# Idle bf16 products in four of TensorE's waiting stretches, in a four-layer transformer kernel

**Profile.** The page is one execution under the profiler, slowest core; times in us unless marked ns, Lnnn a source line. Parts: engine busy times, 40 slices in busy tenths (PEclk is TensorE's granted clock), DMA queues, the critical chain, the costliest instruction groups (busy, mean ns, idle before and its releaser), DMA issues.

```text
span 744.9 us, 16575 instructions; the slowest of 8 cores (717.8 to 744.9 us)
## 1 busy us (share of the span) xinstructions
PE 640.2 (86%) x6983; PEld 430.3 (58%) x6986; DVE 399.4 (54%) x772; ACT 318.1 (43%) x962; POOL 79.3 (11%) x110
## 2 busy tenths in 40 slices
PE   6479989999999899998979999779985959967748
PEld 3246656333646567766656776658962237746537
DVE  2688725444523656565378879552344454423733
ACT  2246644212324756554288676322221513422431
POOL 1511110000001010001000101000005003310100
PEclk9779996999888888888799999979985558976978
DMA  8789306000303000000300000060030040040000
GB/s 190 181 209 265 114 1 227 0 1 0 96 0 49 10 3 1 2 2 2 50 7 3 3 1 3 3 226 1 1 139 0 1 128 4 4 172 2 1 1 4
DMA packets 34793, 39.16 MB, mean 53 GB/s; under 512 B 14240, under 2 KB 32416, under 8 KB 33824
## 3 DMA queue, kind: packets, MB, share of 16 engines
q1 hardware_dynamic: 34720, 38.11, 18.3%
HBM read 31.22 MB, written 4.78 MB: 48 GB/s over the span
## 4 chain that ended last, share of the span: by engine, by line
PE 74%; DVE 12%; ACT 5%; issue 4%; DMA 3%; SPq 0%; POOL 0%; DVEq 0%; ACTq 0%
PE ps L1321 7%; PE ps L1350 6%; PE ps L1121 5%; PE ps L1305 4%; PE ps L1133 4%; PE ps L1122 4%; PE ps L1361 4%; PE ps L330 3%; PE ps L1998 2%; PE ps L774 2%; PE ps L1332 2%; PE ps L1649 2%; PE ps L306 2%; DVE arena L1441 2%; PE ps L1628 2%
## 5 line engine op out<-in xcount | busy, mean ns | idle before, releaser
L1423 DVE TENSOR_REDUCE negmax<-ps 128x4 f32<-128x1024 f32 (+1 forms) x64 | 69.5, 1087 | 57.4 <-PE ps L1321 57.3
L1397 ACT ACTIVATE prob<-ps,negmax 128x256 f32<-128x256 f32 (+1 forms) x176 | 76.7, 457 | 29.9 <-DVE negmax L1423 29.8
L1160 DVE TENSOR_TENSOR prob<-prob,ps 128x512 f32<-128x512 f32 (+1 forms) x36 | 22.6, 628 | 58.8 <-ACT prob L1150 58.6
L1150 ACT ACTIVATE prob<-ps 128x512 f32<-128x512 f32 (+1 forms) x36 | 19.8, 550 | 79.5 <-PE ps L1085 53.0
L831 DVE TENSOR_REDUCE km<-ps 128x2 f32<-128x512 f32 x64 | 41.2, 685 | 10.3 <-PE ps L734 8.9
L1121 PE MATMUL ps<-hT,mA 128*128 128x512 f32 (+1 forms) x88 | 40.4, 545 | 0.7 <-DVE km L1060 0.5
L1397 ACT ACTIVATE km<-ps,negmax 128x256 f32<-128x256 f32 (+1 forms) x80 | 34.9, 461 | 12.9 <-DVE negmax L1423 12.9
L1468 POOL COPY probT<-rsum 128x1024 f32<-128x1024 f32 x16 | 16.6, 1040 | 222.5 <-DVE rsum L1455 222.5
L1133 PE MATMUL ps<-prob,mA 128*128 128x512 f32 (+1 forms) x88 | 38.3, 534 | 2.2 <-DVE prob L1165 1.8
L1321 PE MATMUL ps<-q_all,q_st 64*128 64x256 f32 (+1 forms) x256 | 35.3, 399 | 4.0 <-ACT km L1397 1.5
L1122 PE MATMUL ps<-hT,mA 128*128 128x512 f32 (+1 forms) x88 | 38.2, 519 | 0.0
(11 more groups left out here) (367 smaller groups left out, 1293.1 us busy)
## 6 DMA issues: line engine op xcount, KB each, us to landing
arena<-in_e SPq DMA_DIRECT2D x2, 4096.0 KB, 15.9
arena<-qkscratch SPq DMA_DIRECT2D x16, 256.0 KB, 5.0
qkscratch<-arena SPq DMA_DIRECT2D x16, 192.0 KB, 4.7
mA<-in_m SPq DMA_DIRECT2D x1, 3072.0 KB, 11.4
w<-in_w SPq DMA_DIRECT2D x1, 2240.0 KB, 18.6
mA<-v_all SPq DMA_DIRECT2D x32, 64.0 KB, 2.1
w<-in_relv SPq DMA_DIRECT2D x1, 2048.0 KB, 8.5
mA<-in_m SPq DMA_DIRECT2D x1, 1920.0 KB, 11.9
```

Of the source, the lines that this page charges most:

```text
L1160: nc.vector.tensor_tensor(a, g_sb[:, n % 2, 0:wide_], ps[:, M.gate_bank(n), 0:wide_], ALU.mult).then_inc(M.mixed, 1)
L1397: last = nc.scalar.activation(A.probs(u)[:, nk * i:nk * i + nk], ps[:, 2 * (u % 2) + p, :].rearrange("p (s k) -> p s k", s=2)[:, s, 0:nk], ...
L1423: nc.vector.tensor_reduce(negmax[:, u % 2, :], s, X, ALU.max, negate=True).then_inc(A.maxed.sem, 1)
```

**Timings so far.**

- time, median of 2 runs: 746.81 us (746.65 to 746.97)
- the profiled execution: 746.65 us, span 744.9 us on the slowest core (core 6)
- spans of the cores: 717.8 to 744.9 us
- mean granted TensorE clock: 0.854 on core 6, 0.902 on core 4
- PE, DVE, ACT busy: 640.2, 399.4, 318.1 us
- chain that ended last: PE 74%, DVE 12%, ACT 5%, issue 4%, DMA 3%

**Computes.**

```python
# layer 0 attention: 16 heads of 8, rotary, softmax, output projection
attn_w = softmax((q @ k.T) * scale);  out = einsum('bsd,ed->bse', attn_w @ v, Wo) + bo
# layer 0 feed-forward: 8 experts, top 2, capacity, 2 shared experts
scores = softmax(x @ gate_w.T);  topk_w, topk_idx = top_k(scores, 2)
y = einsum('neh,ne->nh', (silu(g) * u) @ we_down, comb) + shared
# layer 1 feed-forward: 16 experts, top 1, capacity; tokens gathered by one-hot products
mask = one_hot(argmax(logits), 16);  ranks = cumsum(mask, axis=0) - 1
# layer 3 feed-forward block: RMS norm, 16-head attention, RMS norm, 8 experts, top 2
h = rmsnorm(x, ln1_w) -> qkv -> rope -> attention -> wo;  h2 = rmsnorm(x2, ln2_w) -> router -> experts
```

**Change tried.** Products of the bf16 identity with itself, 512 columns each, are written to a PSUM bank that nothing reads at that time. Three go in each of the last three steps of layer 0's attention; one in each step of layer 0's second norm; twelve before and eight after the ranks in layer 1's router; two in each step of the three norms of layer 3's feed-forward part, with six before the last of these norms and fourteen after its logits.

```diff
+        def heat(bank, n):
+
+            for _ in range(n):
+                nc.tensor.matmul(ps[:, bank, :].rearrange("p (k n) -> p k n", n=P), identb[:, :],
+                                 identb[:, :].unsqueeze(1).broadcast_to([P, 4, P]), start=True, stop=True)
+
+        def heated_norm_pe(pe, k, src, wait_src, bank, times=1, has_mean=True):
+            n = Norm(k, src, has_mean)
+            norm_center(pe, n, wait_src)
+            if has_mean:
+                heat(bank, times)
+            norm_vary(pe, n)
+            heat(bank, times)
+            norm_widen(pe, n)
+            heat(bank, times)
@@ the loop of a0_pe
                 if n % 4 == 3 and -1 <= n < PAIRS - 1:
                     a0_turn_maxima(pe, (n + 1) // 4)
+                if n > PAIRS + 1:
+                    heat(0, 3)
                 if n >= 6 and n % 4 == 2:
                     a0_turn_sums(pe, (n - 6) // 4)
@@ l0_ffn_pe
-            norm_pe(pe, 1, xT, x_ready(1))
+            heated_norm_pe(pe, 1, xT, x_ready(1), 5)
@@ l1_ffn_pe
             mm.then_inc(f1["turned"], 1)
+            heat(7, 12)
             ranks_pe(pe, E1, r1["chosen"], r1["ranked"])
+            heat(7, 8)
             pe.wait_ge(f1["tokens"], 1)
@@ l3_ffn_pe
-            norm_pe(pe, 10, xT, x_ready(7))
-            norm_pe(pe, 11, h1T, None, has_mean=False)
+            heated_norm_pe(pe, 10, xT, x_ready(7), 1, 2)
+            heated_norm_pe(pe, 11, h1T, None, 1, 2, has_mean=False)
...
-            norm_pe(pe, 12, h1T, None, has_mean=False)
+            heat(7, 6)
+            heated_norm_pe(pe, 12, h1T, None, 7, 2, has_mean=False)
             logits_pe(pe, 12, E0 + E1 + E2, E3, r3["logits"])
-
+            heat(7, 14)
             weights_pe(pe, 2, QUERIES)
```

**Effect.** Run time went down by 3.8%.

| | before | changed |
|---|---|---|
| time, median | 747.53 us (12 runs, 743.02 to 793.23) | 743.27 us (14 runs, 718.65 to 794.81) |
| ratio | | 0.9622, 95% interval 0.9567 to 0.9676 |
| cores that kept a clock of 1.00 in layer 1's attention, profiled execution | 717.8 to 724.7 us | 710.9 to 716.8 us |
| cores at 0.81 there | 741.6 to 744.9 us | 732.2 and 738.4 us |

The ratio can't be read without one fact: it sets two executions of the changed kernel in which no core had the stretch at 0.81 (718.65 and 720.78 us) against executions of the kernel before that took 743 to 751 us, the time of a core with that stretch. Those 28 us are therefore mostly the stretch; what the added products give is the 5 to 8 us between like cores.

What follows compares the result with a forecast made beforehand. Around the change the kernel was taken as bound by TensorE at half clock (1.2 GHz). Layer 0 3.0, layer 1 1.5 and layer 3 6.0, together 10.5 us off 746.8, gave 736.3 us, between 728 and 744.

Steps and rivals of the forecast that it cites:

- That the clock is what is gained: Layers 0, 1 and 3: the added products do no needed work and can only pay by holding TensorE's clock; 10.5 us together.
- Layer 0, forecast 3.0 us: Logits 1.7, first expert products 2.6, last group's transposes 1.0 us back, 5.3 in all; holding through the norm given half its worth.
- Layer 1's router, forecast 1.5 us: Gathering product of 7.38 us gets about 3 back, less the push from twenty added products, the first twelve at double length.
- Layer 3, forecast 6.0 us: Feed-forward part: norms, projections, first expert products and logits regain clock, less overhang; 6.0 us entered in the sum.
- its own pieces (up to 4.5, 3 and 1, less 1): Layer 3: two norms and projections 4.5, first expert products 3, norm and logits 1; overhang in first two norms costs 1 us.
- The base, 746.8 us: Whole kernel: starting time from which 10.5 us were taken, with TensorE's stretch at 0.81 in it.
- The rival: TensorE's 0.81 stretch starts earlier as the engine works more; 70 us more adds about 16 us, ending at 752; no separate chance.

**Why the prediction missed the measured ratio and where its mechanism held.**

**The main cause.** The recorded ratio of 0.962 (about 28 us) is two things. The first is the change: the added products hold TensorE's clock through waits and give 5 to 8 us, where 10.5 were forecast. In a job with both kernels on one chip the ratio was 0.9929 (0.9889 to 0.9970), and between cores that both had the stretch described next it was 5.3 us (738.5 against 743.8 us). The rest, about 20 us, is not the change: it is a stretch from about 210 to 370 us of the span, for the most part in layer 1's attention, in which a pair of cores is granted 0.81 of full speed, and which some executions lack. Two of 14 executions of the changed kernel had it on no pair and took 718.65 and 720.78 us, while the 12 executions of the kernel before that they were set against all took 743 us or more. Run again in another job, the unchanged kernel had 3 of 19 executions without it, at 725.17 to 726.56 us. Like against like, though from two jobs, that is 719.7 against 726.4 us, the middles of each, a ratio of 0.991.

**That the clock is what is gained: right.** The forecast was that idle products can only pay by keeping the clock from falling to 1.2 GHz. With one column instead of 512 in each of the same 66 products the ratio was 0.9992 (0.9957 to 1.0026), and the clock stood at 0.50 behind layer 0's norm, in layer 1's router and in layer 3 as before. What was misread is where it falls: the forecast had it at 1.00 everywhere else, but core 6 of the kernel before was also at 0.50 from 200 to 204 us, behind two norms ahead of layer 1's attention, and so was core 0 of the changed kernel, as no products are added to those norms. The Trainium skill, page "TensorE: Matmul & The Clock Gate", section "Part 1: The HAM clock gate", says that a busy array, not a count of instructions, releases the clock; by these two kernels of equal instruction count, this chip agrees.

**Layer 0, forecast 3.0 us: the place was misjudged, the net was near.** One product a step was thought too little for the second norm and counted at half. It held: with the added products of layer 0 alone, one in each step of this norm and nine at the end of the attention before it, the clock of core 6 stayed at 1.00 from 110 to 126 us, where it had been 0.61, and the way from the attention's last scores to the first expert product took 16.7 us on seven of eight cores, where it had been 17.0 to 20.1. No run had the norm's products without the nine. The median gain of 2.2 us was then partly repaid, up to 1.4 us, before the end of layer 1's gathering, which the forecast had not reckoned with.

**Layer 1's router, forecast 1.5 us: right for these products alone, not in the whole change.** The forecast was about 3 us off the gathering, less what the twenty products push it back at half clock. With these products alone the gathering got 2.6 us shorter between medians, 4.2 against 6.8 us, and on half of the cores it began 2.4 us later behind products that ran at half clock; on the other half the clock had not fallen when they started. 1.4 us were left at its end. In the whole change less was left: from the start of layer 1's attention to the end of the gathering four of the six cores without 0.81 took 257.3 us and two 254.9 and 255.2, against 257.4 to 258.5 before.

**Layer 3, forecast 6.0 us: too large.** With these products alone the way from the output of layer 3's first attention to the end fell from a median of 64.3 us (65.5 in another trace) to 61.5, by 2.8 to 4.0 us. The forecast took each piece at half clock for half recoverable and charged 1 us for products that overhang a gap; its own pieces (up to 4.5, 3 and 1, less 1) add to 7.5, and it put 6.0 in the sum without a word on the rest. It missed that a fall put off is not a fall removed: the query projections came 3.5 us sooner, but the feed-forward block's attention behind them took 26.1 us instead of 24.1, and on core 2 its first four pairs of score products took 3.3 us instead of 2.0, at a clock of 0.57. The last experts gave 1.8 to 2.4 us.

**The base, 746.8 us with the stretch at 0.81 in it: the step that failed most.** The forecast took this stretch as a fixed part of the kernel, with a rival only for its growing. The profile before already had the evidence against that: four cores of the same program, 717.8 to 724.7 us, had none. What a rare execution without it would do to the time, about 20 us less, was a case that should have had a chance of its own, and it stood in neither the sum nor the range. The median of all executions, 743.27 us, fell inside the range of 728 to 744; the ratio did not: 0.9622 of 746.8 us is 718.6 us. So the fall past 728 us is the luck of two executions without the stretch; by the ratio of 0.9929 the added products alone would have ended at about 741.5 us, inside the range. The rival, that the stretch starts earlier and so lasts 70 us longer, for 16 us more, was seen in its first half only: with layer 0's products alone two cores went to 0.81 at 126 us instead of about 210. But they were back at 1.00 by 290 us, after 159 us of it, and took 742.5 and 741.5 us, as cores with the later stretch do (736.0 to 745.8 us with the same kernel). Whether the added products bring the early start can't be told from one pair of cores, and neither trace of the whole change shows it.

**Open.** What grants 0.81, and why it takes one pair of cores and not its neighbours, was not found. Nor is it settled whether the added products make it more frequent: 26 of 56 pairs had it with them against 29 of 76 without, and in another job 51 of 52 against 82 of 92 (39 of 48 with the products of one column). One pair with it is enough to make an execution about 20 us longer, more than the products give. Three of 12 executions of the kernel before and three of 14 of the changed one took over 760 us, with mean clocks down to 0.77 on some cores of the latter; no trace shows such an execution, and its cause is open too. The parts alone do not add up exactly to the whole, and their spans rest on four or five executions each.

**What to carry to other kernels.**

Read the granted clock of each core by stretch before costing anything: where equal cores differ by 20 us, a comparison of times mixes two populations, and a change is judged between cores that had the same clock. Idle full-width products in TensorE's waits paid here, 5 to 8 us of about 720, but count their gain to the end of the next stages: part of the low clock only moves, and products issued when the clock has already fallen run at half speed on the path. A copy of the added instructions that does almost no work is a cheap test of whether the clock is the cause.

**What the runs showed of the hardware.**

- The grant of 0.81 came to neighbouring pairs of cores: in the profiled execution of the changed kernel cores 0 and 1 had it and cores 2 and 3 of the same die did not (spans 738.4 and 732.2 against 711.4 and 714.4 us). It ended after about 160 us with TensorE still over 90% busy (in the kernel before core 0 was at 0.81 from 212 to 370 us, and TensorE was busy 1.98 of the next 2 us). The Trainium skill, page "TensorE: Matmul & The Clock Gate", section "Part 1: The HAM clock gate", describes a peak-current limiter that takes a whole die to 13/16 of the clock and holds it while the load lasts; 13/16 is the 0.81 seen, but here neither the extent nor the duration agrees, and the measurement decides.
- How often it comes differed more between two jobs, each on a chip of its own, than between the kernels: 29 of 76 pairs in one and 82 of 92 in the other, for the same unchanged kernel.
- With nine added products of 512 columns in the last steps of layer 0's attention and one in each of the three steps of the norm behind it, core 6 was granted 1.00 from 110 to 126 us; without them the mean there was 0.61, with falls to 1.2 GHz. With products of one column in the same places the falls stayed.
